# Cross-attention and grouped FFN: values as stationary operand in four column tiles, probabilities normalised before their transpose

## What was changed

The product is turned round: the values, laid out in VB as 32 columns per batch and group (two heads, each in its own half of the key rows, zeros elsewhere), are stationary, and the transposed probabilities of 128 columns are moving. The four groups write to partitions 0, 32, 64 and 96 of PV, so the output comes out transposed, and the transposes through ON are gone. The denominators are now sums of PR on VectorE with a reciprocal, and GpSimd multiplies PR by them into PN, which TensorE transposes. The inputs of pairs from 4 on are loaded one pair per step, issued in the step that scores the pair four places before, and the values of each pair are loaded from DRAM straight into VB, without ScalarE's copy. VB is zeroed once.

```diff
--- before.py
+++ after.py
...
-        VB = sb("VB", [P, 2 * NG, 2, VW])
-        rec = sb("rec", [P, 2 * NG * 2])
-        ON = sb("ON", [P, 2, P])
+        PN = sb("PN", [P, 2, 512])
+        VB = sb("VB", [P, 2, NG, 2, HD])
+        pden = sb("pden", [P, 2, 8])
+        prec = sb("prec", [P, 2, 8])
...
-            return dict(ln=i + 2, nxt=i + 1, s=i, v=i - 1, o=i - 2, m=i - 3, u=i - 4, d=i - 5)
+            return dict(ld=i + 4, ln=i + 2, nxt=i + 1, s=i, v=i - 1, o=i - 2, m=i - 3, u=i - 4, d=i - 5)
...
-            def load_values(a, b, arrived):
+            def load_values(p):
+
+                if not isinstance(p, int) or p > 0:
+                    sp.wait_ge(pv_done, 2 * p)
+                else:
+                    sp.wait_ge(vb_zero, 1)
                 for n in range(2):
-                    sp.dma_start(V2[64 * n:64 * n + 64, 2 * a:2 * b, :], ctx_keys[:, 2 * a:2 * b, :]).then_inc(arrived, 16)
+                    for b in range(2):
+                        sp.dma_start(VB[64 * n:64 * n + 64, b, :, n, :],
+                                     ctx_keys[:, bass.ds(2 * p + b, 1), :]
+                                     .rearrange("k b (g d) -> k (b g) d", g=NG)).then_inc(v_in, 16)
 
...
-            load_values(EARLY, PAIRS, v_late)
-            load(X, x_rows, MID, PAIRS, x_late)
-            load(CTX, ctx_rows, MID, PAIRS, ctx_late)
-
-            def step(ln, nxt, s, v, o, m, u, d, prep):
+            load_values(0)
+
+            def step(ld, ln, nxt, s, v, o, m, u, d, prep):
+                if ld is not None:
+                    if not isinstance(ld, int) or ld > EARLY:
+                        sp.wait_ge(x_in, 16 * (ld - EARLY))
+                        sp.wait_ge(ctx_in_, 16 * (ld - EARLY))
+                    sp.dma_start(X[:, bass.ds(ld, 1), :], x_rows[:, bass.ds(ld, 1), :]).then_inc(x_in, 16)
+                    sp.dma_start(CTX[:, bass.ds(ld, 1), :], ctx_rows[:, bass.ds(ld, 1), :]).then_inc(ctx_in_, 16)
+                if v is not None and s is not None:
+                    load_values(s)
                 if d is not None:
...
             def probs_t(p, b):
-                pe.wait_ge(probs, 2 * p + b + 1)
+                pe.wait_ge(pn_ready, 2 * p + b + 1)
                 tb = T[2 * b]
                 for g in range(NG):
-                    m = pe.transpose(tb[:, g * P:(g + 1) * P], PR[:, b, g * P:(g + 1) * P], ident[:, :])
+                    m = pe.transpose(tb[:, g * P:(g + 1) * P], PN[:, b, g * P:(g + 1) * P], ident[:, :])
                 m.then_inc(p_t, 1)
 
             def values(p, b):
                 pe.wait_ge(pt_ready, 2 * p + b + 1)
                 if b == 0:
-                    pe.wait_ge(vb_ready, 2 * p + 2)
-                    pe.wait_ge(on_ready, p)
-                w = 2 * VW
+                    pe.wait_ge(v_in, 64 * p + 64)
+                    if not isinstance(p, int) or p > 0:
+                        pe.wait_ge(ot_lo, p)
                 for g in range(NG):
-                    m = pe.matmul(PV[:, (NG * b + g) * w:(NG * b + g + 1) * w], PT[:, b, g * P:(g + 1) * P],
-                                  VB[:, NG * b + g, :, :].rearrange("p h d -> p (h d)"), start=True, stop=True)
+                    m = pe.matmul(PV[32 * g:32 * g + 32, b * P:(b + 1) * P], VB[:, b, g, :, :].rearrange("p h d -> p (h d)"),
+                                  PT[:, b, g * P:(g + 1) * P], start=True, stop=True)
                 m.then_inc(pv_done, 1)
 
...
-                if o is not None:
-                    pe.wait_ge(on_ready, o + 1)
-                    if v is not None:
-                        pe.wait_ge(pt_ready, 2 * v + 1)
-                    for b in range(2):
-                        mm = pe.transpose(T[0][:, b * P:(b + 1) * P], ON[:, b, :], ident[:, :])
-                    mm.then_inc(o_t, 1)
...
-            def v_copy(p):
-                for hp in range(2):
-                    rows = slice(64 * hp, 64 * hp + 64)
-                    act.activation(VB[rows, :, hp, 0:HD], V2[rows, bass.ds(2 * p, 2), :]
-                                   .rearrange("p b (g d) -> p (b g) d", g=NG), ACT.Copy).then_inc(vb_ready, 1)
-
...
             def exps(p, b):
                 act.wait_ge(sub_ready, 2 * p + b + 1)
+                if not isinstance(p, int) or p > 0:
+                    act.wait_ge(pn_ready, 2 * p + b - 1)
                 act.activation(PR[:, b, :], SM[:, b, :], ACT.Exp, scale=SCALE).then_inc(probs, 1)
 
...
-                    act.wait_ge(o_t, o + 1)
+                    act.wait_ge(pv_done, 2 * o + 2)
                     act.activation(OT_hi[:, :, :, :].rearrange("p a b t -> p b a t"),
-                                   T[0][:, 0:2 * P].rearrange("p (b a t) -> p b a t", b=2, a=2), ACT.Copy).then_inc(ot_hi, 1)
+                                   PV[:, 0:2 * P].rearrange("p (b a t) -> p b a t", b=2, a=2), ACT.Copy).then_inc(ot_hi, 1)
...
+            def prob_sum(p, b):
+                dve.wait_ge(probs, 2 * p + b + 1)
+                if not isinstance(p, int) or p > 0:
+                    dve.wait_ge(pn_ready, 2 * p + b - 1)
+                dve.tensor_reduce(pden[:, b, :], PR[:, b, :].rearrange("p (h k) -> p h k", k=KEYS), AX.X,
+                                  ALU.add).then_inc(pden_ready, 1)
+
+            def prob_rec(p, b):
+                dve.wait_ge(pden_ready, 2 * p + b + 1)
+                dve.reciprocal(prec[:, b, :], pden[:, b, :]).then_inc(prec_ready, 1)
+
...
+                if s is not None:
+                    prob_sum(s, 0)
                 if u is not None:
                     gated(u, 1)
+                if s is not None:
+                    prob_rec(s, 0)
...
+                if s is not None:
+                    prob_sum(s, 1)
                 if u is not None:
                     dve.wait_ge(wsum_ready, u + 1)
                     dve.wait_ge(rden_ready, u + 1)
                     dve.tensor_scalar(WG[:, :], wsum[:, :], rden[:, 0:1], 0.5, ALU.mult, ALU.mult).then_inc(wg_ready, 1)
+                if s is not None:
+                    prob_rec(s, 1)
+                if u is not None:
                     gated(u, 2)
-                pv = PV[:, 0:2 * NG * 2 * VW].rearrange("p (h d) -> p h d", d=VW)
-                if v is not None:
-                    dve.wait_ge(pv_done, 2 * v + 2)
-                    dve.reciprocal(rec[:, :], pv[:, :, HD:VW].rearrange("p h d -> p (h d)")).then_inc(rec_ready, 1)
-                if v is not None:
-
-                    dve.wait_ge(rec_ready, v + 1)
-                    dve.tensor_tensor(ON[:, :, :].rearrange("p b (h d) -> p (b h) d", d=HD), pv[:, :, 0:HD],
-                                      rec[:, :].unsqueeze(2).to_broadcast([P, 2 * NG * 2, HD]), ALU.mult).then_inc(on_ready, 1)
...
+            def norm_probs(p, b):
+                pool.wait_ge(prec_ready, 2 * p + b + 1)
+                if not isinstance(p, int) or p > 0:
+                    pool.wait_ge(p_t, 2 * p + b - 1)
+                pool.tensor_tensor(PN[:, b, :].rearrange("p (h k) -> p h k", k=KEYS), PR[:, b, :].rearrange("p (h k) -> p h k", k=KEYS),
+                                   prec[:, b, :].unsqueeze(2).to_broadcast([P, 8, KEYS]), ALU.mult).then_inc(pn_ready, 1)
+
...
+                if s is not None:
+                    norm_probs(s, 0)
                 if u is not None:
                     weigh(u, 0)
+                if s is not None:
+                    norm_probs(s, 1)
 
```

More of the change, by code:

```diff
@@ L47, in xattn_moe_kernel @@
     assert S == 64 and KEYS == 64 and D == 256 and HD == 16 and NH == 16 and B == 2 * PAIRS and E == 32
-    EARLY, MID = 4, 6
-    assert PAIRS > 6
+    EARLY = 4
+    assert PAIRS > 12
     x_rows = x.rearrange("(p b) s d -> (b s) p d", b=2)
@@ L68, in xattn_moe_kernel @@
         CTX = sb("CTX", [P, PAIRS, DK])
-        V2 = sb("V2", [P, B, DK])
         WU_hi = sb("WU_hi", [P, KC, UW], F32R)
@@ L140, in xattn_moe_kernel @@
         ctx_early = sem("ctx_early")
[L141 to L146, removed]
+        x_in = sem("x_in")
+        ctx_in_ = sem("ctx_in_")
+        v_in = sem("v_in")
         bias_in = sem("bias_in")
@@ L156, in xattn_moe_kernel @@
         identr_ready = sem("identr_ready")
-        consts_zero = sem("consts_zero")
+        vb_zero = sem("vb_zero")
         consts_ready = sem("consts_ready")
@@ L168, in xattn_moe_kernel @@
         pv_done = sem("pv_done")
-        o_t = sem("o_t")
         wc_done = sem("wc_done")
@@ L182, in xattn_moe_kernel @@
         sub_ready = sem("sub_ready")
-        rec_ready = sem("rec_ready")
-        on_ready = sem("on_ready")
+        pden_ready = sem("pden_ready")
+        prec_ready = sem("prec_ready")
         ot_lo = sem("ot_lo")
@@ L223, in xattn_moe_kernel @@
         cs_ready = sem("cs_ready")
-        vb_ready = sem("vb_ready")
+        pn_ready = sem("pn_ready")
         aw_ready = sem("aw_ready")
@@ L277, in schedule @@
                 at(i)
-            with eng.Fori(0, PAIRS - 2 - FILL) as t:
```

(19 more changed lines are left out.)

## What the kernel has to compute

```python
def xattn(q, k, v, Wc, bc):            # q = layernorm(x), k = v = ctx_512; 16 heads of 16, 4 heads per group
    scores = jnp.einsum('bghsd,bgtd->bghst', qh, kh) * scale
    probs = jax.nn.softmax(scores, axis=-1)
    out = jnp.einsum('bghst,bgtd->bghsd', probs, vh)
    return out.transpose(0, 3, 1, 2, 4).reshape(b, s, D_MODEL) @ Wc.T + bc
x = x + xattn(layernorm(x), ctx_512, ctx_512, Wc, bc)
x = x + ffn(layernorm(x), ...)         # router, top 8 of 32, 8 groups; gate/up 256 -> 2*96 per group, silu(gate)*up, down
```

## Where the time went without the edit

| | |
|---|---|
| median of 3 runs | 454.81 us (453.27 to 456.13) |
| span of the profiled execution | 451.8 us |
| TensorE matmul busy | 420.0 us (93%) |
| VectorE busy | 341.2 us (76%) |
| ScalarE busy | 293.4 us (65%) |
| GpSimd busy | 198.8 us (44%) |
| mean granted TensorE clock | 0.977 |
| DMA | 14.52 MB, 27457 packets |

### Its profile

The page is one execution under the profiler, slowest core; times in us unless marked ns, Lnnn a source line. Parts: engine busy times, 40 slices in busy tenths (PEclk is TensorE's granted clock), DMA queues, the critical chain, the costliest instruction groups (busy, mean ns, idle before and its releaser), DMA issues.

```text
span 451.8 us, 11088 instructions
## 1 busy us (share of the span) xinstructions
PE 420.0 (93%) x3122; PEld 406.6 (90%) x3122; DVE 341.2 (76%) x1179; ACT 293.4 (65%) x850; POOL 198.8 (44%) x299
## 2 busy tenths in 40 slices
PE   0697889999999999999999999999999999999995
PEld 0597889999999999999999999999999999999995
DVE  3768787777887777778877777788777877786762
ACT  2668776777667667676677676766776667654441
POOL 3311255444545454445454544454445444434533
PEclk9859899999999999999999999999999999999998
DMA  5799300000000000000000000000000000000000
GB/s 120 181 215 326 61 2 12 13 0 12 12 12 12 12 12 12 0 12 12 12 12 12 12 12 1 11 12 12 12 12 12 12 8 4 13 12 13 23 13 24
DMA packets 27457, 14.52 MB, mean 32 GB/s; under 512 B 17554, under 2 KB 27442, under 8 KB 27442
## 3 DMA queue, kind: packets, MB, share of 16 engines
q1 hardware_dynamic: 27298, 14.21, 12.6%
q10 hardware_dynamic: 144, 0.13, 0.2%
HBM read 10.14 MB, written 4.19 MB: 32 GB/s over the span
## 4 chain that ended last, share of the span: by engine, by line
PE 67%; issue 10%; ACT 10%; DVE 5%; SPq 3%; DMA 1%; POOL 1%; ACTq 1%; DVEq 1%; POOLq 0%
PE PV L371 11%; PE U L385 8%; PE U L387 8%; PE U L386 8%; PE SB L353 8%; PE T L396 5%; PE T L361 4%; ACT VB L536 3%; PE SB L403 3%; PE SB L404 3%; PE SB L405 3%; ACT KT L550 3%; DVE X L801 2%; PE T L336 2%; ACT X_hi L623 2%
## 5 line engine op out<-in xcount | busy, mean ns | idle before, releaser
L856 POOL TENSOR_TENSOR GW<-GT,WG 128x384 f32<-128x384 f32 x64 | 53.0, 828 | 111.2 <-DVE WG L781 70.8
L385 PE MATMUL U<-WU_hi,X_hi 128*128 128x384 f32 (+1 forms) x256 | 94.7, 370 | 0.0
L387 PE MATMUL U<-WU_hi,X_lo 128*128 128x384 f32 (+1 forms) x256 | 87.3, 341 | 0.0
L386 PE MATMUL U<-WU_lo,X_hi 128*128 128x384 f32 (+1 forms) x256 | 87.0, 340 | 0.0
L828 POOL TENSOR_TENSOR rs<-ag,half 128x1 f32<-128x1 f32 x64 | 35.3, 551 | 113.8 <-DVE ag L646 113.8
L860 POOL TENSOR_TENSOR AW<-AU,GW 128x384 f32<-128x384 f32 x64 | 64.5, 1008 | 17.0 <-DVE AU L680 13.2
L564 ACT ACTIVATE GT<-U 128x192 f32<-128x192 f32 x128 | 42.0, 328 | 42.4 <-PE U L387 42.4
L371 PEld LDWEIGHTS PV<-VB,PT 128*128 128x128 f32 x512 | 65.7, 196 | 0.0
L371 PE MATMUL PV<-VB,PT 128*128 128x34 f32 x512 | 64.3, 271 | 0.0
L556 ACT ACTIVATE PR<-SM 128x512 f32<-128x512 f32 x64 | 40.6, 636 | 29.6 <-DVE SM L672 29.5
L570 ACT ACTIVATE AT_hi<-T 128x384 fp32r<-128x384 f32 x64 | 32.3, 505 | 40.2 <-PE T L396 40.2
(11 more groups left out here) (85 smaller groups left out, 996.8 us busy)
## 6 DMA issues: line engine op xcount, KB each, us to landing
out<-X SPq DMA_DIRECT2D x32, 128.0 KB, 1.7
X<-in_x SPq DMA_DIRECT2D x1, 3328.0 KB, 18.3
V<-in_ctx SPq DMA_DIRECT2D x2, 896.0 KB, 9.8
GU_raw<-in_L_ffn_gate_up_proj SPq DMA_DIRECT2D x8, 192.0 KB, 3.9
CTX<-in_ctx SPq DMA_DIRECT2D x1, 832.0 KB, 17.0
DN_raw<-in_L_ffn_down_proj SPq DMA_DIRECT2D x8, 96.0 KB, 4.0
X<-in_x SPq DMA_DIRECT2D x1, 512.0 KB, 5.9
WC_raw<-in_L_xattn_Wc SPq DMA_DIRECT2D x4, 64.0 KB, 4.3
```

What stands on the lines that cost most here:

```text
L385: pe.matmul(o, X2_hi[:, k, :], WU_hi[:, k, cols], start=(k == 0), stop=False)
L386: pe.matmul(o, X2_hi[:, k, :], WU_lo[:, k, cols], start=False, stop=False)
L387: m = pe.matmul(o, X2_lo[:, k, :], WU_hi[:, k, cols], start=False, stop=(k == KC - 1))
L856: pool.tensor_tensor(GW[:, cols].rearrange("p (g i) -> p g i", i=I), GT[:, cols].rearrange("p (g i) -> p g i", i=I), WG[:, n * h:(n + 1) * ...
```

## Timing with the edit

The kernel now needs 11.0% more time.

The changed kernel takes 504.41 us (503.02 to 505.62) against 454.22 us before: a ratio of 1.1097, 95% interval 1.1063 to 1.1131. It is 50 us slower.

What follows compares the result with a forecast made beforehand. TensorE, 93% busy, was taken to set the pace; its saving of 1.1 to 1.5 us per pair, mostly given back by VectorE's chain, left about 0.4 us: 32 x 0.4 = 13, 454.8 - 13 = 442 us, range 432 to 457.

Steps and rivals of the forecast that it cites:

- TensorE's saving: In the loop TensorE alone could drop 1.1 to 1.5 us per pair, VectorE's chain giving back most of it.
- The column tiles: In the product, if the four column tiles overlap, perhaps 0.4 us less per batch; otherwise no loss expected.
- VectorE's part: In the loop VectorE's work rises from 10.7 to 11.7 us per pair, about 12.4 with its short waits.
- The sums (0.68 us) and reciprocals: Added on VectorE per pair: two sums over 128x512 at 0.68 us and two reciprocals of 0.15, 1.66 us.
- GpSimd's own part: GpSimd gets two multiplications, about 1.2 us each; at 44% busy it can carry them.
- The strongest way to the slower side: Late expert weights and three GpSimd operations in a row delay TensorE's transposes: 0.4 us more per pair, 467 us.
- The chance of 0.16 on slower: The whole kernel slower by over 1%: chance 0.16, against 0.70 for faster and 0.14 for within 1%.
- The pairwise loads: Input loads per pair have about 8 us between one product's end and the next, and should hide.

## Review

### Why the prediction was wrong

The main cause of the 504.4 us, against 454.2 before and 442 forecast, is a new wait of TensorE. After the change the probability-value product writes the attention output into the PSUM tile PV, from which VectorE's OT_lo (the low part of that output) reads it one step later, and the next pair's first product has to wait for that read: 2.1 to 2.3 us in a step of the loop, 66.3 us in all. Three runs show it. With the first product merely issued later in TensorE's list, behind the third piece of the up projection, the changed kernel took 448.8 us. With the normalisation left out and the wait kept it took 511.2 us. And the kernel before, with that one wait added and no work, went from 453.8 to 539.4 us.

- **The step that failed: the sum had no term for this wait.** The prediction let TensorE save 1.1 to 1.5 us per pair and VectorE's added work take most of it back, which left 0.4 us saved per pair, 13 us in all. It put the wait that the diff itself writes, `pe.wait_ge(ot_lo, p)` ahead of the first product, at nothing, without a reason. The trace of before had what was needed to see it: the product started at 246.96 us, and OT_lo of the pair before ended at 248.67 us (248.28 + 0.39), 1.7 us later. With the wait added to that kernel the product stood idle for 1.71 us.
- **The idle time is not the price of a wait.** In the changed kernel 66.3 us of it cost 55.6 us; in the kernel before 52.5 us of it cost 85.6 us. The wait closes a loop over TensorE, ScalarE and VectorE, whose length is then the step: 13.86 to 13.93 us at full clock, against 12.84 with the same work and the product moved later. And TensorE's granted clock, 1.00 throughout the loop before, is at 0.52 in a stretch of 2 us behind some of the waits, which makes such steps 15.2 us. Of the 55.6 us the longer loop is some 32 (an estimate, 32 x 1.0), and the rest goes with the low clock.
- **TensorE's saving, put at 1.1 to 1.5 us per pair, was right.** With the product later and the normalisation left out the kernel took 405.6 us, and a step 11.24 us instead of 12.88. TensorE was busy for 49.79 us of 50 there against 48.91 before, which is 11.19 against 12.60 us per step: 1.4 us less work, and the rest is idle time that went. The column tiles, put at perhaps 0.4 us less per batch, gave that much: from the start of a batch's product to the start of TensorE's next group it took 0.81 us before (246.96 to 247.77) and 0.35 after (265.98 to 266.33). Two batches' products issued together, sixteen instructions, took 0.65 us, and one batch's eight 0.43, so eight more add 0.22 us. One after the other they would take 0.48 us, an estimate from the 256-column products of the down projection, which follow each other at 0.12 us. So the narrow products overlap, by about a factor of two. The Trainium skill, "TensorE: Matmul & The Clock Gate", Measured speedup vs the span model, has three column tiles 2.38 times as fast; the trace agrees in kind, with about 2.2 for four.
- **VectorE's part, put at 12.4 us per pair with its short waits, was undersized.** With the product later a step took 12.84 us, and VectorE was busy for 46.83 us of 50. The sums (0.68 us) and reciprocals (0.20, put at 0.15) were priced well. What was missing is that some VectorE operations get slower beside GpSimd's: `sel`, which picks the router's experts, took 0.91 instead of 0.18 us, and XS, the low part of the layer norm, 0.92 instead of 0.43, together 1.2 us per pair. So even without the wait the kernel took 448.8 and not 442 us, a ratio of 0.986 to the kernel before; without GpSimd's multiplications, which gave back only `sel`, it took 428.3.
- **GpSimd's own part was right as load** (1.09 us per multiplication, put at 1.2; 54% busy), but the forecast that it "can carry them" counted only GpSimd. Leaving its multiplications out took 20.5 us off, from 448.8 to 428.3.
- **The strongest way to the slower side, as named, did not happen.** It was a late second normalisation, for 467 us. In the changed kernel TensorE's transposes of PN are not what waits; the product is. The chance of 0.16 on slower was not placed on this cause.
- **The pairwise loads hide, as forecast.** With X and CTX loaded in bulk the changed kernel took 503.1 us, and with the values still loaded pair by pair a kernel of 405.6 us was possible.

An account from differences of the measured times: the work that the change takes away -48.7 us, sums and reciprocals +22.7, multiplications on GpSimd +20.5, the wait with its clock +55.6; together +50.1 us. The parts hold in this order only. While the wait is there the normalisation costs nothing (504.4 us with it, 511.2 without), and without the normalisation the wait costs 511.17 - 405.64 = 105.5 us.

### What to carry to other kernels

Before adding up work, list every wait that a change adds or moves, and look up in the trace of before when the waiter would start and when the awaited operation ends. If the second is later, the waiter will stand idle in each step; what that costs depends on how full the waiter is, and if the awaited operation depends on the waiter's own last step it is a loop, whose length can become the step. A buffer that now has a later reader can be freed in time by moving its next writer down the list, which here cost two lines and gave 55.6 us. Work given to an idle GpSimd is not free to a nearly full VectorE: look at which operations with two SBUF inputs would run beside it.

### What the runs showed of the hardware

- VectorE operations with two SBUF tensor inputs ran at a half to a fifth of their speed when they started while a GpSimd operation on two tensors ran: `sel` 0.91 against 0.18 us beside PN (1.04 us), XS 0.92 against 0.43 beside GW (0.83 us). They ended just after the GpSimd operation (`sel` at 200.14, PN at 200.09; XS at 203.55, GW at 203.28). Operations with one of their inputs in PSUM did not slow down: the addition into X took 0.40 to 0.41 us beside GpSimd's multiplication AW in the run with the product later, and 0.41 before. The Trainium skill, "VectorE: DVE Perf Modes", Two Vector instructions with no wait between them, says that VectorE takes the second of two SBUF inputs through a read interface that it shares with GpSimd; the trace agrees with that.
- TensorE's granted clock fell from 1.00 to about 0.5 some 1.5 us after the end of a wait of 2.1 us (product at 235.57 us, 1.00 up to 237 us, 0.52 in the next 2 us), but not after each: the step from 221.10 us kept 1.00 after a wait of 2.31 us. In the run with bulk inputs it held at 1.00 for some 100 us of steps with waits of 2.0 us. What decides is open.
- Column tiles of 32 columns overlap: eight float32 instructions on four of them, with 128 moving columns, added 0.22 us behind eight others, where 0.48 would be due one after the other (the estimate above). From product to next group, eight took 0.35 us, and eight with full-width weights and 34 moving columns 0.81.
